# Edge counting in a four-layer graph network: destination one-hots on ScalarE by pairs, relation ones on VectorE by pairs

### Which function is being tuned?

```python
N, D, E, R = 1250, 768, 20000, 34      # nodes, features, edges (sorted by dst), relations
h = relu(layernorm(x)); x = x + gcn(gcn(h) |> relu)        # L0: uses deg and the adjacency
h = relu(layernorm(x)); x = x + rgcn_then_gcn(h)           # L1: mean over (relation, dst)
h = relu(layernorm(x)); x = x + gat(gat(h) |> relu)        # L2: uses the adjacency as mask and count
h = relu(layernorm(x)); x = x + gcn(h)                     # L3

def gcn_conv(x, W, b, src, dst, n):
    h = x @ W
    deg = segment_sum(ones_like(dst), dst, n)              # self-loops included
    dinv = where(deg > 0, rsqrt(deg), 0)
    return segment_sum(h[src] * (dinv[src] * dinv[dst])[:, None], dst, n) + b

# L1:  seg = edge_type * n + dst;  cnt = segment_sum(ones, seg);  mean = agg / max(cnt, 1)
```

### Which lines change?

ScalarE now makes the destination one-hots: for each pair of slots two Square activations of (destination - column number), then one Relu of (1 - square) over both slots, which gives 1 where they are equal and 0 elsewhere. VectorE keeps the source one-hots and makes the relation ones by pairs of slots instead of four at once, with its waits for free slots placed accordingly. Each tile's work of both engines is split in two: the first group (first_quad) and the others (later_quads), each of which reads the tile's bounds again. The first group of tile t+1 is put on ScalarE ahead of the copy of the raw product and of the transposed counts of tile t, and on VectorE ahead of the inverse counts and the low parts of the tile before. TensorE has one more wait for each pair of slots. Two semaphores of the start are merged into a third.

```diff
@@ -47,6 +45,8 @@
     def __init__(self, sem):
         self.self_hot = sem("adj_self_hot")
         self.hot = sem("adj_hot")
+        self.dst_far = sem("adj_dst_far")
+        self.dst_hot = sem("adj_dst_hot")
         self.mm = sem("adj_mm")
         self.evac = sem("adj_evac")
         self.turned = sem("adj_turned")
@@ -910,6 +910,26 @@
                 act.wait_ge(C.turned, 3 * t)
                 act.activation(adj_t, ps_flat[:, 0:NP], ACT.Copy, accum_out=deg[:, ds(t, 1)]).then_inc(C.evac, 1)
 
+            def quad_hots(t, q, q0, c0):
+                for k in (0, 2):
+                    act.wait_ge(C.mm, q * QUAD + (k + 2))
+                    for m in (k, k + 1):
+                        j = column(c0, q, q0, m)
+                        ins = act.activation(oh[:, m, 0:P], iota_n[:, ds(t * P, P)], ACT.Square, bias=edge[:, 0, ds(j, 1)], scale=-1.0)
+                    ins.then_inc(C.dst_far, 1)
+                    act.wait_ge(C.dst_far, q * 2 + (k // 2 + 1))
+                    act.activation(oh[:, k:k + 2, 0:P], oh[:, k:k + 2, 0:P], ACT.Relu, bias=ones[:, 0:1], scale=-1.0)\
+                       .then_inc(C.dst_hot, 1)
+
+            def first_quad(t):
+                q0, q1, c0 = quads(act, t)
+                quad_hots(t, q0, q0, c0)
+
+            def later_quads(t):
+                q0, q1, c0 = quads(act, t)
+                with act.Fori(q0 + 1, q1) as q:
+                    quad_hots(t, q, q0, c0)
+
             def first_relu(t):
                 act.activation(tile_rows(h_act, t), tile_rows(h_act, t), ACT.Relu, bias=x_shift[:, ds(t, 1)],
                                scale=x_rstd[:, ds(t, 1)]).then_inc(LN.act, 1)
@@ -932,19 +952,32 @@
                                    ACT.Copy).then_inc(C.copied, 1)
 
             act.wait_ge(pre.tile_ctl, 2)
+            act.wait_ge(C.self_hot, 1)
+            first_quad(0)
+            later_quads(0)
             evacuate(0)
             act.wait_ge(LN.x, 16)
             act.wait_ge(LN.rstd, 1)
             first_relu(0)
             first_high(0, False)
+            first_quad(1)
             turned_out(0)
             for t in range(1, NT):
                 first_relu(t)
-            with act.Fori(1, NT) as t:
+            later_quads(1)
+
+            def turn_over(t, more):
                 evacuate(t)
                 first_high(t, True)
+                if more:
+                    first_quad(t + 1)
                 raw_out(t - 1)
                 turned_out(t)
+                if more:
+                    later_quads(t + 1)
+            with act.Fori(1, NT - 1) as t:
+                turn_over(t, True)
+            turn_over(NT - 1, False)
             raw_out(NT - 1)
             act.wait_ge(C.evac, NT)
             act.activation(small[:, 7, 0:NT], deg[:], ACT.Sqrt).then_inc(C.root, 1)
@@ -1293,33 +1326,44 @@
                     dve.tensor_tensor(h_t[:, 1, 2 * g:2 * g + 2, :], first_group(g), h_t[:, 0, 2 * g:2 * g + 2, :].bitcast(F32),
                                       ALU.subtract).then_inc(F.low, 1)
 
-            def one_hots(t, q0, q1, c0):
-                with dve.Fori(q0, q1) as q:
-                    def source(k):
-                        j = column(c0, q, q0, k)
-                        return dve.tensor_scalar(oh[:, k, P:P + NP], iota_n[:], edge[:, 1, ds(j, 1)], None, ALU.is_equal)
-                    j = column(c0, q, q0, 0, ECP - QUAD)
-                    for k in range(2):
-                        dve.wait_ge(C.mm, q * QUAD + (k + 1))
-                        source(k)
-                    dve.wait_ge(C.mm, q * QUAD + QUAD)
-                    dve.tensor_tensor(oh[:, :, 0:P], iota_n[:, ds(t * P, P)].unsqueeze(1).broadcast_to([P, QUAD, P]),
-                                      edge[:, 0, ds(j, QUAD)].unsqueeze(2).broadcast_to([P, QUAD, P]), ALU.is_equal)
-                    dve.tensor_tensor(oh[:, :, P + NP:ohw], iota_n[:, 0:NR].unsqueeze(1).broadcast_to([P, QUAD, NR]),
-                                      edge[:, 2, ds(j, QUAD)].unsqueeze(2).broadcast_to([P, QUAD, NR]), ALU.is_equal)\
-                       .then_inc(C.hot, 1)
-                    for k in range(2, QUAD):
-                        source(k).then_inc(C.hot, 1)
-            one_hots(0, *quads(dve, 0))
+            def quad_hots(q, q0, c0):
+                def source(k):
+                    j = column(c0, q, q0, k)
+                    return dve.tensor_scalar(oh[:, k, P:P + NP], iota_n[:], edge[:, 1, ds(j, 1)], None, ALU.is_equal)
+
+                def relations(k):
+                    j = column(c0, q, q0, k, ECP - 2)
+                    return dve.tensor_tensor(oh[:, k:k + 2, P + NP:ohw], iota_n[:, 0:NR].unsqueeze(1).broadcast_to([P, 2, NR]),
+                                             edge[:, 2, ds(j, 2)].unsqueeze(2).broadcast_to([P, 2, NR]), ALU.is_equal)
+                for k in range(2):
+                    dve.wait_ge(C.mm, q * QUAD + (k + 1))
+                    source(k)
+                relations(0).then_inc(C.hot, 1)
+                dve.wait_ge(C.mm, q * QUAD + 3)
+                source(2)
+                dve.wait_ge(C.mm, q * QUAD + 4)
+                relations(2).then_inc(C.hot, 1)
+                source(3).then_inc(C.hot, 1)
+
+            def first_quad(t):
+                q0, q1, c0 = quads(dve, t)
+                quad_hots(q0, q0, c0)
+
+            def later_quads(t):
+                q0, q1, c0 = quads(dve, t)
+                with dve.Fori(q0 + 1, q1) as q:
+                    quad_hots(q, q0, c0)
+            first_quad(0)
+            later_quads(0)
             dve.wait_ge(LN.root, 1)
             link(dve.reciprocal(x_rstd, x_rstd))
             dve.tensor_tensor(x_shift, x_mean, x_rstd, ALU.mult).then_inc(LN.rstd, 1)
             with dve.Fori(1, NT) as t:
                 first_copy(t - 1)
+                first_quad(t)
                 inverse(t - 1)
-                tile_quads = quads(dve, t)
                 first_low(t - 1)
-                one_hots(t, *tile_quads)
+                later_quads(t)
             first_copy(NT - 1)
             inverse(NT - 1)
             first_low(NT - 1)
@@ -1686,6 +1730,8 @@
                 pe.matmul(ps_flat[:, ds(t * P, P)], ident_bf[:], ident_bf[:], start=False, stop=False, skip_group_check=True)
                 with pe.Fori(q0, q1) as q:
                     for k in range(QUAD):
+                        if k % 2 == 0:
+                            pe.wait_ge(C.dst_hot, q * 2 + (k // 2 + 1))
                         pe.wait_ge(C.hot, q * (QUAD - 1) + max(k, 1))
                         for lo, hi in cuts:
                             ins = pe.matmul(ps_flat[:, lo:hi], oh[:, k, 0:P], oh[:, k, P + lo:P + hi],
```

More of the change, by code:

```diff
@@ L29, in __init__ @@
     def __init__(self, sem):
-        self.pads = sem("pre_pads")
         self.const = sem("pre_const")
-        self.zeros = sem("pre_zeros")
         self.rows = sem("pre_rows")
@@ L441, in _ @@
                 sp.dma_start(stage_a[:, a, :], v[0:P * P].rearrange("(j i) -> j i", i=P)).then_inc(pre.rows, 16)
-            sp.wait_ge(pre.pads, 1)
+            sp.wait_ge(pre.const, 1)
             for a, v in enumerate((dst, src, rel)):
@@ L451, in _ @@
             sp.dma_start(x_state[0:N, :], x).then_inc(x_ready, 16)
-            sp.wait_ge(pre.zeros, 1)
+            sp.wait_ge(pre.const, 2)
             sp.dma_start(x_state[N:NP, :], zero_rows[0:NP - N, 0, :]).then_inc(x_ready, 16)
@@ L613, in _ @@
         def _(pool):
-            pool.memset(stage_b, -1).then_inc(pre.pads, 1)
-            pool.memset(agg_f, 0.0).then_inc(pre.zeros, 1)
+            pool.memset(stage_b, -1).then_inc(pre.const, 1)
+            pool.memset(agg_f, 0.0).then_inc(pre.const, 1)
             pool.memset(ident[:], 0.0).then_inc(pre.const, 1)
@@ L632, in _ @@
             pool.memset(keys, 0).then_inc(pre.const, 1)
-            pool.wait_ge(pre.const, 11)
+            pool.wait_ge(pre.const, 13)
             pool.affine_select(out=ident[:], in_=ident[:], compare_op=ALU.not_equal, fill=1.0, base=0,
@@ L892, in agg_gat @@
                 tile_pairs(act, one)
-            split_high(w_no["L0a"], 0, pre.const, 12)
+            split_high(w_no["L0a"], 0, pre.const, 14)
             for t in range(NT):
@@ L1221, in agg_gat @@
                 tile_pairs(dve, one)
-            dve.wait_ge(pre.const, 12)
+            dve.wait_ge(pre.const, 14)
             dve.tensor_copy(ident_bf[:], ident[:]).then_inc(pre.floats, 1)
@@ L1655, in aggregate @@
                 pe.matmul(ps[0:1, 7, 128:128 + CW], ones[0:NR, 0:1], pos_step, start=True, stop=True).then_inc(K.pe, 1)
-            pe.wait_ge(pre.const, 12)
+            pe.wait_ge(pre.const, 14)
             pe.wait_ge(pre.floats, 3)
```

### What did one profiled run look like?

How to read it: one execution, slowest core, us unless ns; L and a number is a source line. 1 busy time by engine, 2 the same in 40 slices (tenths; PEclk the granted TensorE clock), 3 DMA queues, 4 the chain that set the end, 5 groups by cost and what they waited for, 6 DMA issues and landing times.

```text
span 2666.7 us, 50469 instructions
## 1 busy us (share of the span) xinstructions
PE 2330.6 (87%) x12981; PEld 2175.3 (82%) x13015; DVE 1516.3 (57%) x2625; ACT 1071.3 (40%) x1833; POOL 988.0 (37%) x1138
## 2 busy tenths in 40 slices
PE   3677889879999999999999967888798979977899
PEld 1355789879999999999999965677797979977899
DVE  6655578644444444444444447778456876777534
ACT  3211422324344444444444436555332454456321
POOL 4776200025555555565565557877000000000000
PEclk9999999989999999999999989899899989989899
DMA  6000115355565565566556558777212010021103
GB/s 221 7 0 0 51 48 195 136 178 182 177 206 184 185 199 190 182 192 204 183 195 200 184 185 253 225 234 237 105 36 95 0 42 0 12 71 47 48 12 105
DMA packets 121823, 347.21 MB, mean 130 GB/s; under 512 B 30391, under 2 KB 31371, under 8 KB 121717
## 3 DMA queue, kind: packets, MB, share of 16 engines
q1 hardware_dynamic: 79973, 219.37, 23.5%
q0 software_dynamic: 41808, 127.32, 16.1%
HBM read 258.18 MB, written 92.26 MB: 131 GB/s over the span
## 4 chain that ended last, share of the span: by engine, by line
PE 35%; DMA 22%; issue 18%; DVE 12%; POOL 5%; ACT 4%; POOLq 3%; DVEq 2%; ACTq 0%; SPq 0%
DMA stage<-inv_table,stage 16%; PE ps L1557 15%; PE ps L1625 12%; PE ps L1691 4%; DMA h_act<-h_table,stage 3%; DMA land<-messages,stage 2%; POOL stage L687 2%; POOL land L781 2%; POOLq L671 2%; PE ps L1548 1%; DVE h_act L1136 1%; DVE xw L1515 1%; ACT land L873 1%; DVE land L1197 1%; DVE land L1149 1%
## 5 line engine op out<-in xcount | busy, mean ns | idle before, releaser
L1557 PE MATMUL ps<-w_a,h_t 128*128 128x384 f32 x4968 | 915.9, 340 | 9.7 <-DVE h_t L1053 4.7
L1557 PEld LDWEIGHTS ps<-w_a,h_t 128*128 128x128 f32 x4968 | 867.2, 190 | 20.0 <-issue 12.0
L1625 PE MATMUL ps<-xw,agg_w 128*128 128x384 f32 x2800 | 527.7, 350 | 68.3 <-DVE agg_w L1211 34.0
L1625 PEld LDWEIGHTS ps<-xw,agg_w 128*128 128x128 f32 x2800 | 514.3, 197 | 78.3 <-issue 67.5
L1464 DVE TENSOR_TENSOR h_t<-ps,h_t 128x256 fp32r<-128x256 f32 x408 | 172.5, 423 | 507.5 <-ACT h_t L979 507.5
L1557 PE MATMUL ps<-xw,h_t 128*128 128x384 f32 x2448 | 454.3, 342 | 0.0
L1557 PEld LDWEIGHTS ps<-xw,h_t 128*128 128x128 f32 x2448 | 431.6, 189 | 0.0
L979 ACT ACTIVATE h_t<-ps 128x256 fp32r<-128x256 f32 x408 | 156.8, 384 | 554.3 <-PE ps L1557 420.0
L687 POOL DMA_INDIRECT stage<-slot_table,stage x171 | 181.8, 1063 | 270.0 <-DMA stage<-inv_table,stage 242.3
L1765 PE MATMUL ps<-xw,agg_w 128*128 x736 | 185.4, 387 | 58.2 <-DVE xw L1515 54.9
L781 POOL DMA_INDIRECT land<-messages,stage x184 | 211.3, 1148 | 66.2 <-issue 34.9
(11 more groups left out here) (223 smaller groups left out, 2143.3 us busy)
## 6 DMA issues: line engine op xcount, KB each, us to landing
land<-in_L_gnn_W_rel SPq DMA_DIRECT2D x198, 384.0 KB
messages<-land SPq DMA_DIRECT2D x136, 384.0 KB
land<-x_state SPq DMA_DIRECT2D x40, 384.0 KB, 3.1
messages<-land SPq DMA_DIRECT2D x9, 1536.0 KB, 17.0
land<-in_L_gnn_W SPq DMA_DIRECT2D x10, 1152.0 KB
x_state<-land SPq DMA_DIRECT2D x30, 384.0 KB, 2.3
adj<-x_state SPq DMA_DIRECT2D x10, 384.0 KB, 3.0
h_act<-x_state SPq DMA_DIRECT2D x1, 3840.0 KB, 13.0
```

Of the source, the lines that this page charges most:

```text
L1557: ins = pe.matmul(acc(h), h_t[:, a, k, :], w[:, b, k, h * HF:(h + 1) * HF], start=(k == 0 and a == 0 and b == 0), stop=(stop and k == KB - ...
L1625: ins = pe.matmul(ps[:, 2 + 2 * u + h, 0:wide], agg_w[:, a, b, :], xw[:, c, b, h * HF:h * HF + wide], start=first, stop=last, skip_group_c ...
```

### What were the times without the change?

| | before |
|---|---|
| median of 3 runs | 2652.67 us (2649.36 to 2664.56) |
| profiled execution | 2668.79 us, span 2666.7 us |
| PE busy | 2330.6 us (87%) |
| DVE busy | 1516.3 us (57%) |
| ACT busy | 1071.3 us (40%) |
| PE, DVE, ACT busy in 36 to 291 us (255 us) | 192.16, 157.32, 70.71 us |
| granted TensorE clock in 36 to 291 us | 0.99 |

### What was predicted before the run?

VectorE, through the single buffer of one-hots, was taken to hold TensorE back in the counting. Terms of +18, +4 and +12 us summed to +34, of which 32 were trusted: 2685 us, range 2664 to 2706.

### Did it help?

The kernel now needs 0.57% more time.

| | before | after |
|---|---|---|
| median of 41 runs each | 2657.14 us (2641.03 to 2694.07) | 2673.65 us (2658.52 to 2716.23) |
| ratio to before | | 1.0057, 95% interval 1.0036 to 1.0079 |
| profiled execution, span | 2666.7 us | 2695.2 us |
| first product of tile 0's counting | 38.3 us | 65.1 us |
| first aggregation product (the counting is over) | 305.7 us | 332.9 us |

The change makes the kernel slower by 0.57%, some 15 us (9.6 to 21). In the trace the counting ends 27.2 us later. A few of the slowest runs of either kernel are left out of the ratio; the plain means of all 41 runs differ by 19.3 us.

What follows compares the result with a forecast made beforehand.

Steps and rivals of the forecast that it cites:

- Tile 0: Counting, tile 0: products wait for ScalarE's statistics (until 62.7 us); 13 groups end near 102 instead of 84.3 us, +18.
- Tile 1: Counting, tile 1: later groups stand behind eight activations, +7.5 us, less four groups of 0.85 us: +4 us.
- the high end: Upper end of the range: ScalarE's loop takes over 3 us, or TensorE's clock falls in the new gaps.
- A free group: Counting, each freely running group: 2.7 us instead of 3.55, so 0.85 us less.
- Tiles 2 to 9: Counting: first to second group about 6.2 instead of 3.55 us, +21.6; 11 free groups return 9: +12 us.
- The first group made ahead: Counting: making it ahead saves nothing, as TensorE's own loads set its start.

Runs made afterwards that it cites:

- both starts mended: The changed kernel with tile 0's groups made by VectorE as before and the Relus of tiles 2 to 9 spread over the tiles; ratio 1.0016 (0.9983 to 1.0050).

### Why was the prediction right, and where its terms were off?

The prediction named a slowdown of 32 us with a range from 2664 to 2706 us; measured were 2673.65 us, a ratio of 1.0057 (15 us). The direction was right and the time lies in the range, but the slowdown is about half of the forecast, and the range was wide enough to hold a term that was off by 10 us. (The forecast started from the median of 3 runs, 2652.67 us; the median of 41 is 2657.14 us.) The cause was the one it named: the destination ones went to ScalarE, which works on layer-norm statistics until 62.9 us, and tile 0's counting, which had started at 38.3 us, now starts at 65.1 us. That costs 19.2 of the 27.2 us by which the counting ends later. Point by point:

- **Tile 0, forecast +18 us: +19.2 us.** The start slips by 26.8 us and the 13 shorter groups win back 7.6 us. A wait for the end of the statistics, put alone into the kernel before, moved the end of the counting by 27.1 us: the late start passes through the counting in full. Giving tile 0 back to VectorE alone took 17.6 us off the counting.
- **Tile 1, forecast +4 us: +5.9 us.** The Relus of nine tiles (8.4 us) stood ahead of its later groups, and TensorE waited 5.9 us for them. With eight of them spread over the tiles, tile 1 took 26.2 us instead of 33.2 us. The forecast was +7.5 us for the Relus less 3.4 us for four faster groups. Measured, the second group came 4.45 us later behind the first than before the change, and the four groups won back only 0.5 us, as the granted clock was 0.61 for the 7.5 us behind the wait; the sum had no term for the clock, which stood only among the reasons for the high end. Another 1.9 us the forecast did not have: VectorE makes the ones of tile 1's first group before the low parts of tile 0's transposed activations. The transposes of tile 0's counts wait for these, and tile 1's first products follow behind them.
- **A free group, forecast 2.7 us: 2.88 us.** The forecast added up each engine's work and took the larger. What holds is a round trip through a slot pair: TensorE multiplies two slots (about 1.2 us), ScalarE starts about 0.3 us later, needs 0.69 us for two squares and 0.51 us for the Relu, and TensorE follows 0.13 us later, which makes some 2.9 us. ScalarE and TensorE each wait about 0.5 us for the other in every group. The 0.2 us more for each of 11 free groups are 2 us. One square took 391 ns and one Relu over two slots 508 ns. The Trainium skill, page "ScalarE: Activation LUTs", section "Rules for kernel authors", budgets about 0.3 us for an activation whose bias is one value for each partition, as here, and 0.83 ns an element, which makes 0.41 and 0.51 us as an estimate: the trace agrees within 5%.
- **Tiles 2 to 9, forecast +12 us: +2.2 us. This is the step that failed.** The forecast let 6.2 us pass from a tile's first group to its second, because it took the second set of register loads at the 1.88 us of idle time that the same loads left on VectorE. Measured were 4.46 us. The loads left only 0.16 us of idle time on ScalarE, behind four copies that kept it at work for 2.0 us. Eight such gaps of 4.46 instead of 3.55 us cost 7.3 us, 11 free groups of 2.88 instead of 3.55 us win back 7.4, and 1.6 of the 2.2 us that are left are tile 4's, where the granted clock fell to 0.76 for 7 us. The Trainium skill, page "TensorE: Matmul & The Clock Gate", section "Architectural detail: the array is 16× 32×32, not 1× 128×128", gives ScalarE a queue of eight instructions in strict order; that fits what the trace shows, if the loads run while queued copies wait for the engine. On VectorE, where the loads left 1.88 us before the change, only two instructions of 0.19 and 0.37 us came ahead of them. No run sets the two cases against each other, so this reason is argued, not shown.
- **The first group made ahead, forecast to save nothing: so it is at the full clock.** Without it the first group came 1.5 us later and the second 1.5 us sooner behind it, and tiles 7 to 9, with a granted clock of 1.00, took 0 to 0.1 us longer. The forecast's reason, that TensorE's own loads set the first group's start, holds only with the group ahead: without it TensorE waited 1.3 to 1.4 us more for ScalarE. Tiles 2 to 6, with a granted clock of 0.87 to 0.94, took 5.5 us longer in all, as slow products in the first group are no longer hidden by the wait behind it. That is from one execution, and that the clock is the reason is read from its rows, not tested by a further edit.

The terms of the forecast came to +34 us in the counting, where the trace shows +27.2. With both starts mended, the counting ended 1.7 us behind the kernel before and the ratio was 1.0016 (0.9983 to 1.0050). So the two starts are the cost of the change; in tiles 2 to 9 the faster groups (2.88 instead of 3.55 us) only pay for the gap that the copies leave in each tile.

One thing stays open: how much of the 27.2 us reaches the time. They lie above the interval of the times, 9.6 to 21 us, and above the 19.3 us between the plain means. The late start alone gave 1.0103, 27 us, but with an interval of 1.0037 to 1.0169. With tile 0 given back to VectorE, which took 17.6 us off the counting, the ratio was 1.0055 (1.0009 to 1.0100), no lower than that of the changed kernel. So the cause is shown in the counting, and the times alone don't separate the parts.

One later stretch gets shorter when the counting ends late. Behind the relation phase (the products by relation, about 300 us after the counting) TensorE adds up messages that GpSimd gathers. From the last product of that phase to the first of the messages it was 26.2 us before and 18.5 us after. Over eight traces of this kernel and its variants it was 25.4 to 27.5 us in the three whose counting ends by 316 us and 17.6 to 18.8 us in the five where it ends later. GpSimd's gathers begin 16.5 to 18.8 us behind that last product in the three and 7.1 to 8.4 us in the five. If that holds in every execution, 27.2 less 7.7 leaves 19.5 us, which is inside the interval; this is an estimate from these traces. It is not shown as a net gain: the relation phase ahead of the gap took 928 to 968 us in these traces, with no order by the delay, and all that comes behind the counting took 2361.0 us before and 2362.3 us after. Why GpSimd lags less behind a late counting is not shown either.

### What carries over to other kernels?

Before work moves to an engine that looks idle, read when it is idle, not how much. ScalarE was busy 40% of the span, but at the moment when the first group was due it had 25 us of other work ahead in its order, and in tile 1 another 8 us. Also place engine work as a round trip: where two engines hand single slots back and forth, the period is the sum of the steps through one slot pair, not the work of the busiest engine.

### What did the runs show of the hardware?

Some tiles take 1.6 us longer than their twins with the same number of groups: tile 4 after the change, tiles 3 and 5 with the Relus spread, tiles 4 and 9 with tile 0 by VectorE, tiles 3 and 6 with both starts mended, tiles 2 and 8 when the changed kernel ran again. In the kernel before and in that with the late start alone, tiles with the same number of groups agree within 0.1 us. The stretch in tile 4 of the profile after, between its neighbours (columns as above):

```profile
196.00:204.00 8.00, 4.88 (x29) 2.68 (x28) 2.72 (x7) 5.28 (x13) 5.76 (x7) 1.00 0.01 0
204.00:211.00 7.00, 5.55 (x20) 2.56 (x23) 3.73 (x9) 4.78 (x14) 3.59 (x5) 0.76 0.01 0
211.00:214.00 3.00, 2.61 (x13) 1.04 (x13) 1.89 (x4) 1.67 (x4) 1.99 (x3) 1.00 0.01 0
```

The granted clock is 0.76 there and 1.00 around it, behind the 2.06 us of idle time that the second group now waits in most tiles; it doesn't fall behind every such gap. Over the tiles after tile 0 the granted clock was 0.98 before (85 to 305 us) and 0.92 after (105 to 332 us), so new short gaps in TensorE's work can cost more than their own length. A fallen clock does not always cost time: tiles 5 to 7 after the change have a granted clock of 0.92 and take 20.35 to 20.38 us, like tile 8 at 1.00, as their slow products stand ahead of a wait for ScalarE. The two stretches:

```profile
85.00:305.00 220.00, 168.22 (x920) 120.62 (x953) 122.13 (x265) 56.34 (x106) 140.85 (x158) 0.98 0.02 2
```

```profile
105.00:332.00 227.00, 179.53 (x920) 122.09 (x953) 103.56 (x265) 131.46 (x302) 119.76 (x141) 0.92 0.02 2
```

The first of these two is of the kernel before, the second of the kernel after.
